# Layer norms and key masking on ScalarE, power and scatters on GpSimd, places per batch

### Which function is being tuned?

```python
x = x + xattn(layernorm(x), ctx)      # 16 batches x 256 tokens x 128; 64 context rows of 96; 16 heads of 8
x = x + moe(layernorm(x))             # 64 experts in 8 groups, inner size 64, and one shared expert
# moe, per token:
scores = sigmoid(x @ gate_w.T) + gate_bias
# the best 4 of 8 groups by their largest score, then the best 6 experts of those groups
comb = top6 / (top6.sum() + 1e-8)
routed = sum over the 6 of comb * ((silu(x @ eg.T) * (x @ eu.T)) @ ed.T)
```

### What was edited?

GpSimd loses the centring, the scaling and the key masking, keeps the power -0.5 and the scatters, and scatters a batch one step later, one tile ahead of the power and one behind it. ScalarE normalises x and x2 with a scale and a bias, and makes the four masked copies of k. The sigmoid is taken as half of a tanh plus a half. The ranks of both tiles are counted in one pass over the batch, so places are found once per batch. The payload has two buffers, of which one shares its memory with the page tiles of the second stage. TensorE transposes the raw outputs back before it transposes the maxima.

```diff
-            def centre(n, dst, part, centred):
-                pool.tensor_tensor(dst[:, :, :], xb[...], mv[:, part, 0:1].to_broadcast([P, TPB, D]), ALU.subtract)...
-            def expand_k(n):
-                pool.wait_ge(k_ready, n + 1)
-                pool.tensor_tensor(k_exp[n % 2]..., k_t..., mask_r..., ALU.mult).then_inc(kexp_ready, 1)
+            # gpsimd
+            def body(b):
                 s0, s1, s2, so, s3, s4 = stages(b)
+                if b >= 4:
+                    scatter(b - 4, 0)
+                if b == 4:
+                    scatter(b - 4, 1)
                 if s0 or s3:
+                    inverse_deviations(b)
+                if b > 4:
+                    scatter(b - 4, 1)
...
             # scalar: evacuate_qk
-                act.activation(k_t[:, :], bank_q[:, TOK:TOK + KV], ACT.Identity, bias=bk_s[:, 0:1]).then_inc(k_ready, 1)
                 act.activation(q_t[n % 2][:, :], bank_q[:, 0:TOK], ACT.Identity, bias=bqs_s[:, 0:1], scale=SCALE).then_inc(q_ready, 1)
+                for i in range(HR):
+                    act.activation(k_exp[n % 2][:, i * KV:(i + 1) * KV], bank_q[:, TOK:TOK + KV], ACT.Identity,
+                                   bias=bkm_s[:, i:i + 1], scale=mask_r[:, i:i + 1]).then_inc(kexp_ready, 1)
+            def half_tanh(n):
                 act.wait_ge(logit_done, n + 1)
+                act.activation(sig..., bank_r[:, TOK:TOK + TPB * E], ACT.Tanh, scale=0.5).then_inc(sig_ready, 1)
+            def normalise(n, tile, dst, side, at, done):
+                act.wait_ge(nmr_done, at + 3)
+                for t in range(TPB):
+                    c = tile + t
+                    act.activation(dst[:, t, :], xb[:, TPB * n + t, :], ACT.Identity, bias=nmr[side][:, c:c + 1],
+                                   scale=rstd[side][:, c:c + 1]).then_inc(done, 1)
             # scalar: body
                 if s1:
                     transposed_x(b + 1)
+                if s4:
+                    copy_ranks(b - 3)
                 if so:
                     copy_raw(b - 1)
                 if s2:
                     transposed_max(b)
-                if s4:
-                    copy_ranks(b - 3)
                 if s1:
                     evacuate_qk(b + 1)
                 if s2:
                     exps(b)
                 if s4:
                     fill_payload(b - 3, 1 - side, 0)
+                    fill_payload(b - 3, 1 - side, 1)
                 if s3:
+                    normalise_x2(b - 2, side)
                     transposed_x2(b - 2)
...
                 if s3:
-                    sigmoid_exp(b - 2)
-                if s4:
-                    fill_payload(b - 3, 1 - side, 1)
+                    half_tanh(b - 2)
                 if s0:
-                    scale_x(b + 2, side)
+                    normalise_x(b + 2, side)
...
             # vector: routing
-                chained("one_more", dve.tensor_scalar(flat(sig), flat(sig), 1.0, None, ALU.add))
-                chained("sigmoid", dve.reciprocal(flat(score), flat(sig)))
-                chained("score", dve.tensor_tensor(score[:, :, :], score[:, :, :], gb_s..., ALU.add))
+                chained("score", dve.scalar_tensor_tensor(out=score[:, :, :], in0=sig[:, :, :], scalar=0.5,
+                                                          in1=gb_half..., op0=ALU.mult, op1=ALU.add))
             # vector: body
+                if s0 or s3:
+                    deviations(b)
                 if s4:
-                    find_places(b - 3, 0)
+                    find_rows(b - 3)
                 if so:
                     sum_inverse(b - 1)
                 if s4:
-                    places_to_int(b - 3, 0)
+                    pick_rows(b - 3, 0)
                 if so:
                     divide_by_sum(b - 1)
                 if s4:
-                    find_places(b - 3, 1)
+                    places_to_int(b - 3, 0)
+                if s0 or s3:
+                    shifts(b)
+                if s4:
+                    pick_rows(b - 3, 1)
                 nothing = lambda: None
-                fillers = [(lambda: places_to_int(b - 3, 1)) if s4 else nothing, nothing,
-                           (lambda: add_attention(b - 1)) if so else nothing, nothing]
+                fillers = [nothing, (lambda: places_to_int(b - 3, 1)) if s4 else nothing]
                 if b + 3 < B:
                     fillers += [lambda: first_stats(b + 3, 0), nothing, lambda: first_stats(b + 3, 1)]
+                if so:
+                    fillers += [lambda: add_attention(b - 1)]
             # tensor: count_choosers
-                mm(bank_r[:, 0:TPB * E], before_h[:, :], m)
-                mm(bank_r[:, TPB * E:2 * TPB * E], ones_h[:, :], m).then_inc(ranks_done, 1)
+                mm(bank_r[:, 0:E], before_h[:, :], chosen[:, 0, :])
+                pe.matmul(bank_r[:, E:2 * E], before_h[:, :], chosen[:, 1, :], start=True, stop=False)
+                pe.matmul(bank_r[:, E:2 * E], ones_h[:, :], chosen[:, 0, :], start=False, stop=True)
+                pe.matmul(bank_r[:, 2 * E:3 * E], ones_h[:, :], chosen[:, 0, :], start=True, stop=False)
+                pe.matmul(bank_r[:, 2 * E:3 * E], ones_h[:, :], chosen[:, 1, :], start=False, stop=True).then_inc(ranks_done, 1)
             # tensor: body
                     values(b - 1)
+                if s4:
+                    count_choosers(b - 3)
+                if so:
+                    transpose_back(b - 1)
                 if s2:
                     transpose_max(b)
-                if s4:
-                    count_choosers(b - 3)
                 if s1:
                     project(b + 1)
                 if s2:
                     shifted_scores(b)
-                if so:
-                    transpose_back(b - 1)
```

More of the change, by code:

```diff
@@ L59 @@
 TAKEN = -1.0e38
-ROUTE_STEPS = 20
-PLACE_STEPS = 21
+ROUTE_STEPS = 18
+PLACE_STEPS = 30
 NCONST = 9
-MADE = 12
+MADE = 13
 def build(nc, x, ctx_rows, wq, bq, wk, bk, wv, bv, wo, bo, gate_w, gate_bias, eg, eu, ed, sg, su, sd, out, pages, results):
@@ L118, in build @@
         gb_s = sb("gb_s", [P, E])
-        eps_s = sb("eps_s", [P, 2 * TPB])
+        gb_half = sb("gb_half", [P, E])
+        bkm_s = sb("bkm_s", [P, HR])
         minus_half = sb("minus_half", [P, 2 * TPB])
@@ L128, in build @@
         ve = sb("ve", [P, 2 * TPB])
+        nmr = [sb(f"nmr{i}", [P, 2 * TPB]) for i in range(2)]
         rstd = [sb(f"rstd{i}", [P, 2 * TPB]) for i in range(2)]
@@ L164, in build @@
         next_page = [sb(f"next_page{t}", [P, E]) for t in range(TPB)]
-        rank = sb("rank", [P, E])
+        rank = sb("rank", [P, TPB, E])
         filled_to = sb("filled_to", [P, E])
+        full = sb("full", [P, E])
         opens = sb("opens", [P, E])
+        first = sb("first", [P, E])
         jump = sb("jump", [P, E])
-        jumped = sb("jumped", [P, E])
-        row = sb("row", [P, E])
+        jumped = sb("jumped", [P, TPB, E])
+        row = sb("row", [P, TPB, E])
         move = sb("move", [P, E])
         picked = sb("picked", [P, TOPK, E])
[L173 to L178, removed]
+        expert_f = sb("expert_f", [P, TPB, TOPK])
+        place = sb("place", [P, TPB, TOPK])
+        place_i = [[sb(f"place_i{i}_{t}", [P, TOPK], I32) for t in range(TPB)] for i in range(2)]
+        pg_all = sb("pg", [P, SLOTS * QUAD, PC])
+        pg = [pg_all[:, j * QUAD:(j + 1) * QUAD, :] for j in range(SLOTS)]
+        payload = [buf.rearrange("p (t k) c -> p t k c", t=TPB)
+                   for buf in (sb("payload", [P, TPB * TOPK, PC])[:, :, :], pg_all[:, 0:TPB * TOPK, :])]
         codes = [sb(f"codes{j}", [P, QUAD], I32) for j in range(SLOTS)]
@@ L216, in build @@
         payload_x, place_ready, code_ready, digits_done, packed = sem("payload_x"), sem("place_ready"), sem("code_ready"), sem("digits_done"), sem("packed")
-        scattered = [sem(f"scattered{t}") for t in range(TPB)]
+        scattered = [[sem(f"scattered{i}_{t}") for t in range(TPB)] for i in range(2)]
         wgu_done, wgu_ready, wd_done, wd_ready = sem("wgu_done"), sem("wgu_ready"), sem("wd_done"), sem("wd_ready")
@@ L308, in _ @@
             prefill(FILLS - 1)
-            for t in range(TPB):
-                sp.wait_ge(scattered[t], 16 * TOPK * B)
+            for i in range(2):
+                for t in range(TPB):
+                    sp.wait_ge(scattered[i][t], 16 * TOPK * B // 2)
             def load_quads(i, first):
@@ L362, in _ @@
                       allow_small_or_imprecise_dtypes=True).then_inc(made, 1)
-            pool.iota(base2[:, :], [[P, E]], base=2 * P, channel_multiplier=0,
+            pool.iota(base2[:, :], [[P, E]], base=P, channel_multiplier=0,
                       allow_small_or_imprecise_dtypes=True).then_inc(made, 1)
-            for t in range(TPB):
-                pool.iota(payload[t][:, :, CODE].bitcast(I32), [[1, TOPK]], base=t * P * TOPK - TOK * TOPK,
-                          channel_multiplier=TOPK).then_inc(made, 1)
```

(151 more changed lines are left out.)

60 lines of the change are left out of this document (30 added, 30 removed).

### Where does the old version spend its time?

How to read it: one execution, slowest core, us unless ns; L and a number is a source line. 1 busy time by engine, 2 the same in 40 slices (tenths; PEclk the granted TensorE clock), 3 DMA queues, 4 the chain that set the end, 5 groups by cost and what they waited for, 6 DMA issues and landing times.

```text
span 953.3 us, 11656 instructions
## 1 busy us (share of the span) xinstructions
PE 554.1 (58%) x3190; PEld 431.1 (45%) x3190; DVE 435.7 (46%) x2071; ACT 293.1 (31%) x791; POOL 501.5 (53%) x574
## 2 busy tenths in 40 slices
PE   2767676666565674410677677777566577768000
PEld 1545444444343453300566566666555466657000
DVE  2257566765666665671222222223222222232398
ACT  1453333433333332210332332333233233233000
POOL 2216656666566655776355566555456665656300
PEclk9897555767767567555776776668667666766555
DMA  4343122222222223111321122222222222320495
GB/s 133 131 174 118 36 84 80 84 86 86 82 86 84 84 82 119 43 49 55 89 55 45 47 63 76 84 72 84 71 77 75 80 81 73 86 76 21 168 274 174
DMA packets 82767, 85.04 MB, mean 89 GB/s; under 512 B 22310, under 2 KB 68658, under 8 KB 82704
## 3 DMA queue, kind: packets, MB, share of 16 engines
q1 hardware_dynamic: 64016, 56.67, 19.8%
q0 software_dynamic: 14336, 25.52, 8.0%
q10 hardware_dynamic: 4352, 2.10, 0.7%
HBM read 39.49 MB, written 48.92 MB: 93 GB/s over the span
## 4 chain that ended last, share of the span: by engine, by line
PE 36%; another core or an unknown queue 24%; DVE 14%; issue 11%; ACT 10%; DMA 2%; SPq 1%; POOL 1%; POOLq 0%; DVEq 0%; ACTq 0%
PE bank_s L959 11%; PE bank_o L959 6%; DVE routed L940 5%; PE bank_s L955 4%; PE bank_s L1020 3%; ACT p_t L488 3%; PE bank_r L959 3%; PE bank_s L1025 2%; ACT y_s L594 2%; PE bank_q L955 2%; PE bank_q L959 2%; PE bank_w L955 2%; DVE minus_max L664 1%; PE bank_o L1086 1%
## 5 line engine op out<-in xcount | busy, mean ns | idle before, releaser
L451 POOL DMA_INDIRECT results<-y_s,codes x256 | 251.8, 984 | 191.3 <-ACT y_s L594 105.7
L401 POOL DMA_INDIRECT pages<-payload,place_i x192 | 186.6, 972 | 124.0 <-issue 120.0
L959 PE MATMUL bank_o<-w_d,h_t 64*128 x512 | 100.9, 355 | 60.6 <-DVE h_t L918 45.5
L959 PEld LDWEIGHTS bank_o<-w_d,h_t 64*128 64x128 f32 x512 | 86.3, 252 | 74.8 <-issue 74.6
L959 PE MATMUL bank_s<-w_gu,pxt 128*128 x512 | 107.9, 377 | 19.7 <-ACT pxt L462 12.0
L594 ACT ACTIVATE y_s<-bank_o,scales 128x128 f32<-128x128 f32 x256 | 73.2, 369 | 149.3 <-remote 99.8
L918 DVE COPY h_t<-bank_q 64x256 f32<-64x256 f32 x128 | 53.9, 421 | 130.4 <-remote 62.7
L959 PEld LDWEIGHTS bank_s<-w_gu,pxt 128*128 128x128 f32 x512 | 94.5, 275 | 31.1 <-issue 31.0
L902 DVE TENSOR_TENSOR h_s<-bank_s,s_act 128x256 f32<-128x256 f32 x64 | 27.2, 424 | 160.6 <-ACT s_act L604 111.3
L955 PE MATMUL bank_s<-ident,pg 128*128 128x128 f32 x256 | 54.2, 352 | 28.6 <-DVE expert_i L896 28.6
L955 PEld LDWEIGHTS bank_s<-ident,pg 128*128 128x128 f32 x256 | 45.4, 192 | 36.3 <-issue 33.1
(11 more groups left out here) (156 smaller groups left out, 1000.4 us busy)
## 6 DMA issues: line engine op xcount, KB each, us to landing
pg<-pages SPq DMA_DIRECT2D x64, 262.0 KB
pages<-empty SPq DMA_DIRECT2D x21, 786.0 KB
w_gu<-results SPq DMA_DIRECT2D x16, 768.0 KB, 4.6
results<-y_s,codes POOLq DMA_INDIRECT x256
pages<-payload,place_i POOLq DMA_INDIRECT x192
raw_w<-in_L_ffn_eg_w SPq DMA_DIRECT2D x16, 128.0 KB
raw_w<-in_L_ffn_eu_w SPq DMA_DIRECT2D x16, 128.0 KB
raw_w<-in_L_ffn_ed_w SPq DMA_DIRECT2D x16, 128.0 KB
```

The lines of the kernel that those rows point to most:

```text
L401: pool.indirect_dma_start(out=pages[:, :], out_offset=bass.IndirectOffsetOnAxis(ap=place_i[t][:, k:k + 1], axis=0), in_=payload[t][:, k, : ...
L451: pool.indirect_dma_start(out=results[:, :], out_offset=bass.IndirectOffsetOnAxis(ap=codes[j][:, g:g + 1], axis=0), in_=y_s[j][:, g, :], i ...
L959: return pe.matmul(dst, w, v, start=True, stop=True)
```

### How fast was the old version?

| what | value |
|---|---|
| time, median of 3 | 958.93 us (958.63 to 961.08) |
| the profiled execution | 955.1 us, span 953.3 us |
| TensorE, VectorE, ScalarE, GpSimd busy | 58%, 46%, 31%, 53% of the span |
| batches (first stage) | about 0 to 450 us |
| pages of the experts (second stage) | about 460 to 880 us |
| sums and stores (third stage) | about 880 to 953 us |

### What was predicted before the run?

It took the TensorE-ScalarE round trip to bound the batch loop, with VectorE nearly bounding and GpSimd not. 959 us less 21 us in 16 batches and 8 us in the drain gave 930 us, range 890 to 988 us.

### Did it help?

The kernel now needs 1.4% more time.

The changed kernel took 971.94 us (median of 10 runs, 968.21 to 989.13) beside 958.78 us for the kernel before (median of 10, 952.34 to 968.97). The ratio is 1.0141, 95% interval 1.0095 to 1.0186; ratios leave out runs in a slower state of the chip, as the two of 985.94 and 989.13 us here. The forecast was 930 us, and 890 to 988 us as its range.

A forecast was written before the change was run, and what follows sets the result against it.

The forecast's parts named there:

- The earlier maxima and counts shorten the unnamed wait: a net 1.3 us per batch.: Batch loop: VectorE reaches the next maxima some 5 us earlier, shortening a 5.32 us TensorE-ScalarE wait; 21 us in 16 batches.
- the rival: Batch loop: that wait is TensorE's own work; longer ScalarE sequence plus back transposes add 2.2 us per batch, 994 us; slower 0.36.
- the forecast gain of 29 us: Whole kernel: 21 us from 16 batches and 8 us from the drain, taking 959 us to 930 us.
- on the chain, up to 2 us: Batch loop: ScalarE's second norm, masked k copies, and payload copies ahead of transposed x2 cost up to 2 us.
- GpSimd isn't the bound: Steady batch loop: GpSimd has slack, since it waits 5.49 us for the first scatter.
- Scatters start earlier in the drain: 8 us: Drain after the last batch: places found for both tiles at once start scatters earlier, saving 8 us.

### Why was the prediction wrong?

The main cause of the slowdown is one reordering in TensorE's list: the raw attention outputs are transposed back before the maxima of the next batch and not after the shifted scores. With that order alone put back, the changed kernel took 953.34 us instead of 971.94 us (0.9975 of the time before instead of 1.0141), and a batch 23.97 us instead of 25.47 us. With that order alone put into the kernel before, it took 993.66 us (1.0376), and a batch 27.42 us instead of 25.14 us. Times per batch are means over twelve batches of one profile each.

- **"The earlier maxima and counts shorten the unnamed wait: a net 1.3 us per batch." This is the step that failed.** The wait of some 5 us per batch, whose releaser the trace doesn't name, was put down to VectorE's late maxima, and the new order of the back transposes was charged nothing in the sum. VectorE's work did shrink by 49 us, and its two waits went; the unnamed wait stayed, 5.21 us beside 5.32 us, in another place. In the changed kernel it belongs to GpSimd's scatters: with two scatters per batch instead of twelve, and the other engines' lists in the batch loop the same, a batch took 19.20 us and the waits without a name were gone. That the wait of the kernel before is of the same kind is likely but was not tried.
- **The back transposes were priced only inside the rival, at a share of 2.2 us per batch.** TensorE works its list in order. In the new order it waits for ScalarE's raw copy (0.9 us) and does four transposes (0.66 us) before it can touch the maxima, 1.6 us by the trace; putting them back gained 1.50 us per batch. That the two agree may be in part luck: the long waits moved to other places at the same time, and in the kernel before the same reordering cost 2.28 us per batch. The rival's own ground, that the unnamed wait is TensorE's work, is not borne out: with two scatters TensorE did the same 3238 instructions.
- **The rest of the change gained less in a batch than was forecast.** With the old order in TensorE's list the twelve batches took 14.0 us less than before, and the reordering took back 18.0 us: the 3.9 us that they lost. Those 14.0 us are 1.17 us per batch, close to the forecast 1.3 us, but by luck. Half of them, 6.9 us, come from one batch (18.05 us beside 24.90 us) in which GpSimd issued six scatters instead of twelve, as the others go out a step later than before; the other eleven gained 0.65 us each (24.51 beside 25.16 us). The six scatters put off are sent after the last batch's maxima, 54 instead of 48. With that order put back the kernel took 0.9975 of the time before (0.9923 to 1.0028), so even then the forecast gain of 29 us was not there.
- **The added ScalarE work "on the chain, up to 2 us" was not what made the kernel slower, as far as tried.** With the second norm moved off that place the time stayed at 1.0207 of the kernel before (1.0089 to 1.0325), no better than the whole change. The masked copies and the payload copies were not moved by themselves.
- **"GpSimd isn't the bound" was right in the word and wrong in what followed from it.** GpSimd waits 5.49 us ahead of a batch's scatters before the change, and 4.2 and 5.2 us in a batch after it, yet other engines wait while its scatters go out. How much that costs hangs on what falls into the run. Twelve scatters in a row go with 25.14 us per batch in the kernel before and, nearly unbroken, with 23.97 us in the changed kernel with the old order of the back transposes; with the new order, all twelve ahead of the power or all behind it made 1028.82 and 1027.59 us, 30 us per batch.
- **"Scatters start earlier in the drain: 8 us" had the wrong sign.** The drain, from the last batch's maxima to the first page, took 85.1 us instead of 80.7 us in the profiled pair. One scatter per tile left 55.9 us of it, so the scatters account for about a third. What made it 4.5 us longer isn't settled. GpSimd sends 54 scatters there instead of 48, and with the back transposes put back it was still 54 and 85.0 us; but with both tiles scattered together, 48 were left, and the drain took 85.1 and 83.6 us, and the kernel before with only the reordering took 84.3 us with 48.
- **6.0 us of the profiled difference lie in the page stage, which has the same code** and which the forecast left as it was. Its length in the profiles was 444.1 and 443.9 us with places found tile by tile, and 450.1, 444.5, 447.3 and 449.3 us with places found once per batch. Whether the other layout of the pages costs a few microseconds or this is spread stays open.

Put together, the forecast took 21 us off the batches and 8 us off the drain; in the profiled pair the batches lost 3.9 us, the drain 4.5 us and the page stage 6.0 us. The range of 890 to 988 us held the time; the direction was wrong.

### What carries over to other kernels?

An engine's idle time shows that it is not the bound, not that its work is free for the others: before moving work off the engines that look busy, find out what ends the long waits without a named releaser, most cheaply by leaving out the suspected instructions once. A reordering inside an in-order list is a cost term of its own: each instruction moved ahead of the one that the others wait for brings its own time and its own wait with it. A mean over batches can hide one odd batch: look at each before a mean that agrees with a forecast is taken as a proof. A large change is best priced part by part, since here a gain of 14 us and a loss of 18 us were in one diff.

### What did the runs show of the hardware?

While GpSimd issues a run of indirect scatters, some waits of other engines end long after the recorded end of what they wait for. In the changed kernel a batch with six scatters took 20.4 us, with twelve in two runs mostly 25.2 to 26.2 us, with twelve in one run 29.8 us (a mean), and with two scatters 19.2 us. With the old order of the back transposes six went with 18.05 us, and twelve in one run or nearly so (gaps up to 2 us) with 22.95 to 25.61 us. The kernel before takes 25.14 us with twelve in one run. So the number of scatters counts in both orders, and the length of a run doesn't by itself.

Several such waits on TensorE's results end around the end of the run. ScalarE's exponentials start at 230.85, 5 us behind TensorE's records and 0.3 us before the last scatter ends. With all twelve scatters ahead of the power, the copy of the weights starts 8.5 us behind TensorE's records and 2 us behind the last scatter, after a wait of 11.55 us. Not every result is late: in that same run, which starts at 205.12, ScalarE's copies at 206.38 and 208.67 waited 0.53 and 1.63 us and had TensorE's records as their named releasers.

VectorE has gaps too at times: in the drain, while scatters went out, its chain of dependent steps on 64 columns went on with gaps of about a microsecond. In a batch of the loop the same steps had none as the scatters set in (223.29 to 223.93), and no run shows what causes the gaps:

```profile
430.62 0.35 DVE L758 TENSOR_TENSOR_SCAN next_page<-opens,next_page,zeros 128x64 f32<-128x64 f32 x1 [1.31 <-DVE pg L756]
...
432.03 0.23 DVE L763 TENSOR_TENSOR first<-next_page,opens 128x64 f32<-128x64 f32 x1 [0.94 <-DVE fill L760]
```

Whether it is the issue on GpSimd, the writes of the DMA engines, or the signals between the engines that are in the way, or whether TensorE itself ends later than its modelled records, was not told apart; leaving out scatters took away part of all of these.

The Trainium skill, page "SBUF — State Buffer", section "SBUF: two separate sides", says that on the engine side only the port pair shared by VectorE and GpSimd causes contention, and that TensorE and ScalarE never wait on anyone there. Waits on TensorE's results grew from 0.32 to 5.29 us with the scatters, so that port pair alone does not account for what is seen here.
